# Raw statistics in place of averages, image 3 last, weight work ahead of the statistics, and a last stage in two halves

## What was changed

Six edits, all in the order of work or in small operations:

1. In convolutions 0 and 1 image 3 gets its side taps first and its six main taps last (`finish`), behind a wait for its last side tap.
2. A normalisation exchanges raw `bn_stats`: PE multiplies the 24 statistics of a partition by a permutation that swaps the two halves, DVE copies its own 24 to PSUM, and one `bn_aggr` reads both. The root takes scale and epsilon itself, and the reciprocal follows it. Fillers are 8 and 11.
3. In DVE's list the weights of convolution 3 and the six constants come before all statistics of convolution 1.
4. In attention `low_part` moves from the seventh to the eighth tile of an image, and `lsq_scales` is cut into four pairs after tiles 5, 7, 9 and 13.
5. The box stage has one sum of all raw statistics (`h_parts`, 48 numbers) for two averages, and normalises, transposes and copies in two halves; ACT's residual copies move behind them.
6. The last statistics go in two halves of eight channels, the first between groups of the box multiplication. Pieces 0 to 3 are scaled on ACT and added on POOL; pieces 4 to 14 as before, 15 on DVE alone.

```diff
+            def finish(k):
+
                 side_taps(k, 0, 1)
-                side_taps(k, 2, 3)
+                arrived(k, 3, 0)
+                arrived(k, 3, 1)
+                side_taps(k, 2, 3, begin=True)
                 swap_images()
                 side_taps(k, 1, 0, stop=True)
                 swap_images()
-                side_taps(k, 3, 2, stop=True)
+                side_taps(k, 3, 2, stops=(2,))
+                pe.wait_ge(sides_done, swaps[0] + 1)
+                swaps[0] += 1
+                main_taps(k, 3, 0, begin=False)
+                main_taps(k, 3, 1, begin=False, stop=True)
...
                 keep_busy(4, spare)
-                pe.wait_ge(bn_mv[k], 1)
-                mm(ps[:, BANKS[1 - k][0], 0:2], consts[:, K_AVG2:K_AVG2 + 128], mv[:, k, :],
-                   start=True, stop=True).then_inc(bn_avg[k], 1)
-                keep_busy((9, 15)[k], spare)
+                pe.wait_ge(bn_stat[k], NB)
+                mm(ps[:, BANKS[1 - k][1], 0:6 * NB], consts[:, K_SWAP:K_SWAP + 128],
+                   st[:, k].rearrange("q b n -> q (b n)"), start=True, stop=True).then_inc(bn_other[k], 1)
+                keep_busy((8, 11)[k], spare)
...
-                V.bn_aggr(mv[:, k, :], st[:, k].rearrange("q b n -> q (b n)")).then_inc(bn_mv[k], 1)
-                dve.wait_ge(bn_avg[k], 1)
...
+                V.tensor_copy(both[:, 1, :], st[:, k].rearrange("q b n -> q (b n)")).then_inc(bn_own[k], 1)
+                dve.wait_ge(bn_own[k], 1)
+                dve.wait_ge(bn_other[k], 1)
+                V.bn_aggr(mv[:, k, :], both).then_inc(bn_var[k], 1)
...
             tanh_weights(2)
-            link_stats(1, 0)
             tanh_weights(3)
             inner_normalisation()
-            link_stats(1, 1)
-            link_stats(1, 2)
-            link_stats(1, 3)
+            for b in range(NB):
+                link_stats(1, b)
...
             box_rows(1)
             box_columns(0)
+            box_columns(1)
             box_rows(2)
-            box_columns(1)
+            final_means(0)
             box_rows(3)
+            final_variances(0)
             box_columns(2)
             box_columns(3)
-            pe.wait_ge(f_stat, 1)
+            final_means(1)
+            final_variances(1)
...
+            def pool_sum(o):
+                pool.wait_ge(f_lin, SUM_POOL.index(o) + 1)
+                G.tensor_tensor(fo[:, o, :], fo[:, o, :], xf[:, o, :], ALU.add).then_inc(f_sum, 1)
+                pool.wait_ge(f_sum, SUM_POOL.index(o) + 1)
+                G.tensor_scalar(fo[:, o, :], fo[:, o, :], 0.0, None, ALU.max).then_inc(f_out_pool, 1)
```

More of the change, by code:

```diff
@@ L396, in side_taps @@
                     for a in range(n):
-                        end = stop and (part, a) == last
+                        ends = stops or ((even, odd) if stop else ())
+                        end = (part, a) == last
                         o = mm(ps[:, BANKS[k % 2][odd], :], wq[64:128, k, 3 + a, :],
                                image(part, odd, a + down, -1, slice(64, 128)),
-                               start=begin and part == a == 0, stop=end)
+                               start=begin and part == a == 0, stop=end and odd in ends)
                         e = mm(ps[:, BANKS[k % 2][even], :], wq[0:64, k, 3 + a, :],
[L402 to L405, removed]
+                               image(part, even, a, 1, slice(0, 64)), start=False, stop=end and even in ends)
+                for i, last_tap in ((odd, o), (even, e)):
+                    last_tap.then_inc(conv_done[k] if i in ends else sides_done, 1)
             swaps = [0]
@@ L723, in _ @@
-            act.wait_ge(f_bias, 1)
-            for o in range(OC):
+            for half in range(2):
+                s_ = slice(8 * half, 8 * half + 8)
+                run(hs[:].rearrange("q (s r) -> q s r", r=H)[:, s_, :],
+                    ps[:, H_BANK, :].rearrange("q (r s) -> q s r", s=S2)[:, s_, :],
+                    ACT.Relu, bias=h_b[:], scale=h_a[:]).then_inc(h_ready, 1)
+            act.wait_ge(hblk_zero, 1)
+            for half in range(2):
+                act.wait_ge(tr_ready, half + 1)
+                for q in range(2):
+                    block_copy(q, half, lambda o, i: run(o, i, ACT.Copy)).then_inc(hblk_act, 1)
@@ new lines, in _, with final_relu @@
+            for o in SUM_POOL:
+                run(fo[:, o, :], ps[:, F_BANKS[o // 2], 128 * (o % 4):128 * (o % 4) + 128], ACT.Identity,
+                    bias=f_b[:, o:o + 1], scale=f_a[:, o:o + 1]).then_inc(f_lin, 1)
+            def final_relu(o):
+                act.wait_ge(f_add, o + 1 - len(SUM_POOL))
+                run(fo[:, o, :], fo[:, o, :], ACT.Relu, bias=f_b[:, o:o + 1]).then_inc(f_out, 1)
+            final_relu(4)
+            final_relu(5)
+            final_sqrt(1)
+            final_relu(6)
@@ L725, in _ @@
+            final_relu(7)
+            act.wait_ge(f_bias, 2)
+            for o in range(8, OC):
                 if o not in RELU_DVE:
-                    act.wait_ge(f_add, o + 1)
-                    run(fo[:, o, :], fo[:, o, :], ACT.Relu, bias=f_b[:, o:o + 1]).then_inc(f_out, 1)
+                    final_relu(o)
         @block.vector
@@ L1043, in _ @@
+            final_variance(1)
+            final_sum(5)
+            final_scale(1)
+            final_sum(6)
+            final_shift(1)
+            for o in range(7, OC):
+                final_sum(o)
+            for o in RELU_DVE:
+                final_relu(o)
         @block.gpsimd
```

303 lines of the change are left out of this document (172 added, 131 removed).

## The program it belongs to

```python
# stage 0: attention over the 1024 pixels of an image, then two 1x1 convolutions added
scores = einsum('bci,bcj->bij', c_, b_);  A = softmax(scores, axis=1)
e = x + alpha * einsum('bcj,bkj->bck', d_, A);  x = conv1x1(e, wd1, bd1) + conv1x1(e, wd2, bd2)
# stage 1: two 3x3 convolutions with rounded weights, batch statistics after each, residual
out = relu(batchnorm(conv3x3(x, lsq(w1)), gamma1, beta1))
x = relu(batchnorm(conv3x3(out, lsq(w2)), gamma2, beta2) + x)
# stage 2: two 3x3 convolutions with 4-bit weights and fixed statistics, 4-bit outputs
# stage 3: 64 -> 16 channels, batch statistics, relu, box filter 16 -> 64, batch statistics
h = relu(bn_train(einsum('oc,bchw->bohw', w1, x), g1, b1))
h = bn_train(box_conv(h, x_min, x_max, y_min, y_max), g2, b2);  return relu(x + h)
```

## Baseline

| what | us |
|---|---|
| median of three runs | 177.82 |
| the profiled execution | 178.52 |
| its span in the trace | 176.7 |
| PE busy / DVE busy / ACT busy / POOL busy | 154.5 / 109.8 / 88.8 / 48.4 |

### One profiled run, no edit

How to read it: one execution, slowest core, us unless ns; L and a number is a source line. 1 busy time by engine, 2 the same in 40 slices (tenths; PEclk the granted TensorE clock), 3 DMA queues, 4 the chain that set the end, 5 groups by cost and what they waited for, 6 DMA issues and landing times.

```text
span 176.7 us, 2910 instructions
## 1 busy us (share of the span) xinstructions
PE 154.5 (87%) x1107; PEld 74.7 (42%) x1107; DVE 109.8 (62%) x269; ACT 88.8 (50%) x143; POOL 48.4 (27%) x95
## 2 busy tenths in 40 slices
PE   7988999989989999999999879937999999999500
PEld 1253423242222422223378357803556566689400
DVE  1286568987787889998152736287813395224592
ACT  3336265767476766576260099901925402462063
POOL 6010499999999930000040000000000000000000
PEclk9999999999999999999999999995799999999955
DMA  3593000000000000000000000000000000000014
GB/s 90 132 316 155 4 0 0 2 2 0 0 6 0 0 0 0 4 0 0 0 0 0 2 4 0 0 0 0 0 4 0 0 0 4 4 0 4 0 61 178
DMA packets 1885, 4.28 MB, mean 24 GB/s; under 512 B 208, under 2 KB 592, under 8 KB 1744
## 3 DMA queue, kind: packets, MB, share of 16 engines
q1 hardware_dynamic: 1728, 3.97, 6.7%
q10 hardware_dynamic: 144, 0.13, 0.3%
HBM read 3.06 MB, written 1.05 MB: 23 GB/s over the span
## 4 chain that ended last, share of the span: by engine, by line
PE 64%; DVE 21%; issue 7%; ACT 4%; DMA 2%; DVEq 0%; ACTq 0%
PE ps L388 12%; PE ps L358 11%; PE ps L347 11%; PE ps L398 9%; DVE nmax L872 6%; PE ps L441 4%; DVE st L935 2%; PE ps L550 2%; DMA wbc<-wa 2%; PE ps L499 2%; DVE dz L786 2%; PE ps L321 2%; PE ps L559 2%; PE ps L310 2%; PE ps L401 1%
## 5 line engine op out<-in xcount | busy, mean ns | idle before, releaser
L590 ACT ACTIVATE probs<-ps,nmax 128x1024 f32<-128x1024 f32 x32 | 35.6, 1114 | 28.8 <-DVE nmax L872 28.2
L872 DVE TENSOR_REDUCE nmax<-ps 128x1 f32<-128x1024 f32 x32 | 39.0, 1220 | 9.7 <-PE ps L347 9.4
L358 PE MATMUL ps<-probs,dz 128*64 128x512 f32 x128 | 33.0, 615 | 1.2 <-DVE dz L786 0.9
L347 PE MATMUL ps<-c,b 64*128 64x512 f32 x128 | 32.1, 614 | 1.0 <-ACT probs L590 1.0
L388 PE MATMUL ps<-img,wq 128*128 128x512 f32 x84 | 23.1, 420 | 1.0 <-ACT img L590 0.5
L398 PE MATMUL ps<-img,wq 64*128 64x512 f32 x72 | 20.2, 418 | 0.4
L401 PE MATMUL ps<-img,wq 64*128 64x512 f32 x72 | 20.3, 420 | 0.0
L388 PEld LDWEIGHTS ps<-img,wq 128*128 128x128 f32 x84 | 15.2, 189 | 9.4 <-issue 3.8
L347 PEld LDWEIGHTS ps<-c,b 64*128 64x128 f32 x128 | 10.9, 186 | 19.1 <-ACT probs L590 8.7
L358 PEld LDWEIGHTS ps<-probs,dz 128*64 128x64 f32 x128 | 6.6, 135 | 24.7 <-DVE dz L786 12.4
L398 PEld LDWEIGHTS ps<-img,wq 64*128 64x128 f32 x72 | 12.6, 185 | 6.5 <-issue 2.3
(11 more groups left out here) (160 smaller groups left out, 197.8 us busy)
## 6 DMA issues: line engine op xcount, KB each, us to landing
wraw<-wconv SPq DMA_DIRECT2D x1, 1152.0 KB, 9.1
xd<-x SPq DMA_DIRECT2D x4, 256.0 KB, 5.5
out<-box_t SPq DMA_DIRECT2D x4, 256.0 KB, 2.3
consts<-cst SPq DMA_DIRECT2D x1, 322.0 KB, 5.4
wdd<-wa SPq DMA_DIRECT2D x1, 192.0 KB, 2.4
parm<-par SPq DMA_DIRECT2D x1, 163.0 KB, 2.4
wbc<-wa ACTq DMA_DIRECT2D x1, 131.0 KB, 4.1
```

Source lines behind the costliest of these rows:

```text
L347: last = mm(o[:, 512 * p:512 * p + 512], b32[across, b % 2, j], c32[across, b % 2, :], start=True, stop=True)
L358: last = mm(y[64 * p:64 * p + 64, :], dz[:, g % 4, :], probs[:, g % 3, 512 * p:512 * p + 512], start=False, stop=t == JT - 1)
L590: return nc.scalar.activation(o, i, f, **kw)
L872: V.tensor_reduce(nmax[:, i:i + 1], slot(("S", i)), AX.X, ALU.min).then_inc(max_ready, 1)
```

## Timing with the edit

Run time went down by 4.9%.

| | before | after |
|---|---|---|
| median of six runs | 178.26 us | 169.61 us |
| ratio, 95% interval | | 0.9513, 0.9474 to 0.9552 |
| span of the profiled execution | 176.7 us | 167.8 us |

A forecast was written before the change was run, and what follows sets the result against it. DVE bounds the stretch around normalisation 1, PE convolutions and attention, small-step chains box stage and end. Terms -0.9 - 1.0 - 6.4 - 1.6 - 0.3 = -10.2 take the median from 177.82 to 167.6 us, range 165.3 to 170.8.

The forecast's parts named there:

- Normalisation 1: Between convolutions 1 and 2: earlier DVE work and fewer, full-clock fillers save 6.4 us, bounds -4.5 and -7.
- The first rival (clock down): Between convolutions 1 and 2: clock falls all the same, main taps end about 9.4 us behind PE's end; 169.1 us, chance 0.07.
- the one of the DVE part alone: Fillers or another wait hold convolution 2 4.0 us behind the residual sum; taps end at 9.8, time 169.5 us, chance 0.07.
- root with its hand-over 0.33: In normalisation 0's chain from aggregate to first image: ACT's root and its hand-over take 0.33 us of a 1.70 us sum.
- Attention: Attention tiles: small DVE operations in pairs and a later `low_part` close two PE holes, -0.9 us, bounds 0 and 1.1.
- Box stage: Up to the first row multiplication: cheaper exchange, halves and fewer copies left behind save 1.6 us, bounds -0.5 and -2.2.
- Only the second half, 0.71, stays behind: Box stage: of DVE's block copies, 1.42 us, only the second half, 0.71 us, stays behind the last transposes.
- End: From first row multiplication to ACT's last piece: statistics in halves and POOL's help give -0.3 us, bounds -1.3 and +1.2.
- the three small operations beside POOL: At the end: three small DVE operations run beside POOL, +0.3 us in all; port locks would make the end 1.2 longer.
- "0" for POOL's pieces: At the end: POOL's four pairs, some 0.8 us each, finish ahead of the last pieces and add 0 us.
- the rival of POOL's load: At the end: POOL loads code for 6.00 us in the tail, stores start 3.2 us later; 171.8 us, chance 0.09.
- The clock in convolutions 2 and 3: Rival for a slower kernel: the clock stays at half through convolutions 2 and 3, 17.1 us more, 184.7 us, chance 0.02.

The follow-up runs named there:

- the second trace: The changed kernel run once more, unchanged, with a profile in which the box stage's clock stayed full: 169.42 us, ratio 0.9539 to the kernel before.

## Review

### Why the prediction was right, and where it was off

**Normalisation 1 (-6.4, was -5.87).** Each step is in the rows: no weight work between the last tap and the statistics, the clock at 1.00, fillers at 0.23 us, one statistic behind the convolution. The first rival (clock down) and the one of the DVE part alone are out: main taps end 8.33 us behind PE's end, not 9.4 or 9.8. Edit 3 undone and the fillers left out bring back one or the other piece. Of the missing 0.5, 0.33 is the next point (the sum starts 2.79 behind PE's end, not 2.46); 0.08 is the wait in `finish` (from the first image to PE's end 14.17 us in place of the 13.83 without edit 1, so 0.34, not 0.26); the rest lies between the sum and the end of the taps (5.54 in place of 5.45).

**The exchange of raw statistics was put 0.4 us too cheap.** In normalisation 0 from PE's end (96.17) to the first image (99.01) 2.84 us pass, not 2.46. The estimate for `bn_aggr` held (0.37 against 0.38). The step that failed is "root with its hand-over 0.33" (timeline of normalisation 0 after):

```profile
98.00 0.39 ACT L607 ACTIVATE bn_std<-mv,consts,lsq_sq 128x1 f32<-128x1 f32 x1 [8.60 <-DVE mv L964]
98.49 0.16 DVE L968 RECIPROCAL bn_rstd<-bn_std 128x1 f32<-128x1 f32 x1 [0.39 <-ACT bn_std L607]
```

From root to reciprocal 0.49; the wait of 0.28 before was behind a root of 0.20. Four hand-overs of 0.04 to 0.07 more than I took make the rest (0.22). That takes from the gain of normalisations 0 and 1, and some 0.1 from that of the box stage (0.45 in place of 0.55).

**Attention (-0.9, was -0.48).** Right for the edit (1.08 by the experiment that undoes it), short for the kernel as a whole. What failed is a term that the prediction does not have: it prices edit 4 as if POOL worked beside it at its old time, and edit 6 moved POOL's work 7 us ahead. Without that shift the line is -0.87 and -0.80 (58.07 and 58.14 us against 58.94), the forecast. Not every wait behind the 0.4 to 0.5 us was followed, but DVE's operations do change beside POOL. Two small operations and two `dz` after the change, from DVE's timeline:

```profile
32.65 0.62 DVE L856 TENSOR_TENSOR lsq_sq<-lsq 128x2 f32<-128x2 f32 x1
33.30 0.54 DVE L857 TENSOR_TENSOR lsq_gain<-lsq,parm 128x2 f32<-128x2 f32 x1
...
46.60 0.82 DVE L828 TENSOR_SCALAR dz<-d,rz 128x64 f32<-128x64 f32 x1
...
49.83 0.77 DVE L828 TENSOR_SCALAR dz<-d,rz 128x64 f32<-128x64 f32 x1
```

and the one hole that PE's timeline shows there, behind the last of them:

```profile
50.66 1.08 PE L374 MATMUL ps<-probs,dz 128*64 128x512 f32 x4 [0.38 <-DVE dz L828]
```

I took a pair at 0.55 us; this one takes 1.2, and a `dz`, 0.25 us at 35.20, takes 0.82. POOL is busy beside them all. The Trainium skill, page "SBUF — State Buffer", section "SBUF: two separate sides", gives one port pair shared as a lock by DVE and GpSimd; the trace agrees in size, since the excess of 0.37 to 0.57 us is of the order of POOL's own operations there (eight in 4.64 us, 0.58 each). It does not hold for every operation: the `dz` at 35.20 keeps its 0.25 us beside POOL's `TENSOR_SCALAR` operations (eight in 2.94 us). And without pieces on POOL, where such `TENSOR_SCALAR` operations run at that time, the `dz` of 49.83 takes 0.50 (at 49.79) and PE shows no wait for it. No run here took POOL's work in attention away altogether.

**Box stage (-1.6, was -0.79 and -1.16).** Two steps failed. "Only the second half, 0.71, stays behind": four half copies take 1.80 us on DVE, 0.45 each, and in the second trace they end 1.45 us behind the last transpose, where the two whole ones ended 1.53 behind it, so cutting them bought next to nothing. And the clock, of which nothing was said there, fell in the profiled execution: transposes took 1.68 us in place of 1.17 in the second profile. Lifting it with fillers gave back little: the transposes then start 0.95 us behind `hs` in place of 0.61, and of the 0.37 us that the fall costs (6.56 against 6.19) 0.15 is gained (6.41).

**End (-0.3, was +0.21 and -0.10).** That the total came near is luck: two errors nearly cancel. ACT's last piece came 0.7 us earlier, at full clock 1.0 (16.86 in place of 17.88), where 0.3 was forecast. The +0.5 for the added sums on PE less two statistics was 0.04 (the last statistics end 9.10 us behind the row multiplication, 9.06 before), and the three small operations beside POOL took 0.17, 0.24 and 0.17 us (0.17, 0.16 and 0.17 without pieces on POOL), 0.1 more in all, not 0.3 and far from 1.2. Against that, the step that failed is the place where the sum stops: ACT's last piece. The stores behind it did not come earlier. POOL's pairs took 1.1 us, not 0.8, and SP asks for all four first, so four stores of 256 KB went out at once. "0" for POOL's pieces should have been +0.9; the rival of POOL's load had such a price for four stores at once (1 us), the forecast's own sum had not. Four experiments bear this out: moving ACT's work alone gives 0.02 us, moving the stores 0.5, both 0.8, taking POOL out 1.25.

**The other rivals.** POOL has no load in the tail: its first sum starts at 158.51, 0.64 us behind ACT's first piece. The clock in convolutions 2 and 3 is 1.00. Over the stretches that the change touches the sum is -7.5 (-0.48 - 0.60 - 5.87 - 0.79 + 0.21) in place of -10.2. The profiled execution after the change still comes within 1.3 us of the forecast for it (169.58 against 168.3), because its start was 1.3 us luckier. At full clock, in the second trace, the sum is -8.05, and the medians of six differ by 8.65.

**The range.** Its lower end is 178.52 - 13.0, for the profiled execution; from the median it would be 164.8. The upper end of about 170.5 is not added up: the five upper bounds together give -4.3, so 173.5.

### To carry to other kernels

Work that a waiting engine can do before its wait belongs there; here one such move in DVE's list was worth 5.2 us in its stretch (2.8 in the time), because DVE's lateness also left PE idle and its clock down. Gains of edits that shorten one wait do not add: price them together. At the end of a kernel follow the sum to the last store's landing, not to the last computation: a helper engine that delays the first store can cost more than it takes off the others. And when work is given to an engine, compare its whole timetable before and after: here pieces at the end of POOL's list moved its work at the start.

### What was not expected of the hardware

A root on ACT over one column took 0.20 us in the kernel before, without tensors for scale and bias, 0.29 with the bias as a tensor (`h_std`; 0.30 over the eight columns of `f_std`), 0.39 with both (`bn_std`); the operands were not varied one by one. POOL's work in attention began 7 us earlier once its list had four more pairs of operations at the end; why is not shown. And the clock in a stretch of short PE pieces can differ between executions of one kernel: 0.50 and 1.00 in the same 2 us of the box stage.
